# Linear attention by pairs of heads for both tiles, window results sharing rows and one normalisation, in a two-layer attention kernel

## The diff under test

The two tiles' linear scores are made together, and heads 2k and 2k+1 side by side: new stacks qlin and klin hold the even head in rows 0 to 63 and the odd head in rows 64 to 127, and one matmul gives a pair's 128 by 256 scores. B.lin is then four pieces in place of two for each tile, and B.lpv runs once per batch element with 256 columns. The window product B.pv is made per block of 64 columns, even and odd head added up in the same 32 output rows (the value tile vw has zeros where the other head's columns are), so its result is 128 by 256 where it was 128 by 512. B.o transposes the window and the linear result into one bank, with the two layouts alike; B.lo is gone. B.norm is one reciprocal and one multiply; the 1e-6 is added as the bias of ScalarE's copy of the linear result. Four DMAs per batch element are added (qlin, klin) and one short one goes away. ORDER is another list. The masks' copy for four heads is replaced by a broadcast operand.

```diff
-    A.xT:0 C.q0:0 B.lin0:0 B.lin1:0 B.s0:0 B.s1:0 A.qk:0 B.d0:0 A.rest:0 A.enc:0 P.v0:1 B.d1:0 C.q1:0 P.v1:1
-    L.load:0 C.t0:0 C.q0:1 C.s0:0 A.emid:0 B.s2:0 B.lpv:0 B.lin0:1 A.load:0 B.lin1:1 C.t1:0 C.d0:0 B.d2:0 C.e0:0
-    A.mid:0 B.s3:0 A.elo:0 B.t0:0 C.n0:0 B.d3:0 B.t1:0 A.lo:0 C.s1:0 B.t2:0 B.s0:1 C.d1:0 C.t0:1 B.d0:1
-    B.t3:0 B.s1:1 C.e1:0 A.w0:0 A.w1:0 C.q1:1 A.vw:0 B.pv:0 C.p0:0 A.w2:0 B.d1:1 C.n1:0 B.s2:1 B.t0:1
-    C.s0:1 C.t1:1 B.d2:1 B.lo:0 B.o:0 C.d0:1 B.t1:1 B.norm:0 B.lpv:1 B.s3:1 C.p1:0 C.s1:1 B.t2:1 C.e0:1
-    B.d3:1 C.d1:1 C.e1:1 P.v2:1 C.n0:1 C.n1:1 P.k0:0 C.y:0 B.t3:1 P.k1:0 B.lo:1 A.rd:0 C.fin:0 B.pv:1
-    C.p0:1 B.cT:0 B.o:1 B.norm:1 C.p1:1 B.op:0 L.norm:1 C.y:1 B.cT:1 P.v3:1 B.op:1 K.vo:1 B.xT:0 K.kT:1
-    C.fin:1 A.hi:0 B.xT:1
+    A.xT:0 C.q0:0 C.q1:0 B.lin0:0 B.lin1:0 B.lin2:0 B.s0:0 B.s1:0 P.v0:1 B.d0:0 B.d1:0 A.qk:0 A.rest:0 C.t0:0
+    C.q0:1 B.lin3:0 A.enc:0 B.t0:0 C.s0:0 B.s2:0 C.t1:0 C.d0:0 A.mid:0 A.emid:0 A.lo:0 C.e0:0 B.s3:0 L.load:0
+    B.d2:0 A.elo:0 A.load:0 B.d3:0 B.lpv:0 C.q1:1 P.v1:1 B.t1:0 A.vw:0 C.s1:0 C.n0:0 A.hi:0 B.t2:0 B.t3:0
+    C.d1:0 C.e1:0 C.t0:1 B.s0:1 B.s1:1 C.n1:0 A.w0:0 B.pv:0 B.d0:1 C.t1:1 C.p0:0 B.d1:1 C.s0:1 B.s2:1
+    C.d0:1 B.d2:1 B.s3:1 B.t0:1 B.t1:1 C.p1:0 C.s1:1 B.d3:1 B.t2:1 B.o:0 A.w1:0 C.d1:1 C.e0:1 C.e1:1
+    C.n0:1 C.n1:1 P.k0:0 B.t3:1 B.norm:0 L.norm:1 P.v2:1 P.k1:0 C.y:0 B.pv:1 C.p0:1 B.cT:0 C.p1:1 B.o:1
...
+    B.norm:1 A.w2:0 A.rd:0 B.op:0 C.fin:0 C.y:1 B.cT:1 P.v3:1 B.xT:0 B.op:1 K.kT:1 K.vo:1 C.fin:1 B.xT:1
...
-        kst = two("kst", [128, H0, T + S], BF16)
-
-        vw = two("vw", [128, NJ, H0, NVO])
+        kst = two("kst", [128, H0, T], BF16)
+        qlin, klin = two("qlin", [128, PAIRS, T], BF16), two("klin", [128, PAIRS, 2 * S], BF16)
+
+        vw = two("vw", [128, NJ * 2 * PAIRS * 3 * VC + NVO - 2 * VC])
...
                             else:
-                                sp.dma_start(kst[p][r, :, :], ki[:, :, :]).then_inc(a_st[p], 16)
+                                sp.dma_start(kst[p][r, :, :], ki[:, :, 0:T]).then_inc(a_st[p], 16)
+                        for e in range(2):
+                            r = slice(64 * e, 64 * e + KR)
+                            of_e = lambda a: a.rearrange("r (k e) c -> e r k c", e=2)[e]
+                            sp.dma_start(qlin[p][r, :, :], of_e(qi)).then_inc(a_lin[p], 16)
+                            sp.dma_start(klin[p][r, :, S * e:S * e + S], of_e(ki)[:, :, T:T + S]).then_inc(a_lin[p], 16)
...
-                    if name in ("B.lin0", "B.lin1"):
-                        i = int(name[-1])
-                        if i == 0 and j == 0:
-                            pe.wait_ge(a_st[p], b.same(7 * 16, 7 * 16))
-                        for k in range(4):
-                            for e in range(2):
-                                h = 2 * (4 * i + k) + e
-                                last = mm(r[64 * e:64 * e + 64, 128 * k:128 * k + 128], kst[p][0:KS, h, T:T + S],
-                                          qst[p][0:KS, h, j, :, :].rearrange("r e t -> r (e t)"), start=True, stop=True)
+                    if name in ("B.lin0", "B.lin1", "B.lin2", "B.lin3"):
+                        i = int(name[-1])
+                        if i == 0:
+                            pe.wait_ge(a_lin[p], b.same(4 * 16, 4 * 16))
+                        for k in range(2):
+                            last = mm(r[:, T * k:T * k + T], klin[p][0:KS, 2 * i + k, :], qlin[p][0:KS, 2 * i + k, :],
+                                      start=True, stop=True)
                         last.then_inc(ring_filled[bank], 1)
...
-                        for h in range(H0):
-                            n, q = h // 4, slice(NVO * (h % 4), NVO * (h % 4) + NVO)
-                            last = mm(r[q, 128 * n:128 * n + 128], vw[p][:, j, h, :], pt[:, h, :], start=True, stop=True)
+                        for n, e, o in itertools.product(range(2), range(2), range(2)):
+                            for g in range(4):
+                                k = 4 * n + g
+                                at = ((2 * j + e) * PAIRS + k) * 3 * VC + VC * o
+                                last = mm(r[NVO * g:NVO * g + NVO, 128 * n + W * e:128 * n + W * e + W], vw[p][:, at:at + NVO],
+                                          pt[:, 2 * k + o, W * e:W * e + W], start=o == 0, stop=o == 1)
...
                     if name == "B.lpv":
-                        drained(pe, ring_drained, st, "B.lin0", j, own=bank)
-                        drained(pe, ring_drained, st, "B.lin1", j, own=bank)
+                        for i in range(4):
+                            drained(pe, ring_drained, st, f"B.lin{i}", j, own=bank)
                         for k in range(PAIRS):
                             n, q = k // 4, slice(NVO * (k % 4), NVO * (k % 4) + NVO)
-                            last = mm(r[q, 128 * n:128 * n + 128], vbd[p][:, k, :], wt[:, k, :], start=True, stop=True)
+                            last = mm(r[q, T * n:T * n + T], vbd[p][:, k, :], wt[:, k, :], start=True, stop=True)
...
                     if name == "B.o":
+                        if j == 0:
+                            drained(pe, ring_drained, st, "B.lpv", 0, own=bank)
+                        for n in range(2):
+                            tr(r[:, 128 * n:128 * n + 128], lT[:, n, j, :, :].rearrange("c e t -> c (e t)"), ident[:, :])
                         drained(pe, ring_drained, st, "B.pv", j, own=bank)
-                        for n in range(4):
-                            last = tr(r[:, 128 * n:128 * n + 128], oT[:, n, :], ident[:, :])
-                        last.then_inc(ring_filled[bank], 1)
-                    if name == "B.lo":
-                        drained(pe, ring_drained, st, "B.lpv", j, own=bank)
                         for n in range(2):
-                            last = tr(r[:, 128 * n:128 * n + 128], lT[:, n, :], ident[:, :])
+                            last = tr(r[:, 256 + 128 * n:256 + 128 * n + 128], oT[:, n, :], ident[:, :])
                         last.then_inc(ring_filled[bank], 1)
...
                         filled_before(act, ring_filled, st, "B.o", j)
-                        cp(oT[:, :, :].rearrange("c n t -> c (n t)"), r).then_inc(ring_drained[bank], 1)
+                        cp(oT[:, :, :].rearrange("c n t -> c (n t)"), r[:, 0:256]).then_inc(ring_drained[bank], 1)
                     if name == "B.lpv":
                         act.wait_ge(ring_filled[bank], fill)
-                        filled_before(act, ring_filled, st, "B.lo", j)
-                        cp(lT[:, :, :].rearrange("c n t -> c (n t)"), r[:, 0:256]).then_inc(ring_drained[bank], 1)
+                        filled_last(act, ring_filled, st, "B.o", 1)
+                        for n in range(2):
+                            last = nc.scalar.activation(lT[:, n, :, :, :].rearrange("c j e t -> c e j t"),
+                                                        r[:, T * n:T * n + T].rearrange("c (e j t) -> c e j t", e=2, j=NJ),
+                                                        ACT.Identity, bias=eps_col[:, :])
...
                     if name == "B.norm":
-                        (win_bank, win_fill), (lin_bank, lin_fill) = st.ring("B.o", j), st.ring("B.lo", j)
+                        bank, fill = st.ring("B.o", j)
+                        heads = ring[:, bank, :].rearrange("t (x c) -> t x c", c=NVO)[:, :, 0:2 * VC].rearrange("t x (o d) -> t x o d", d=VC)
+                        dve.wait_ge(ring_filled[bank], fill)
+                        v.reciprocal(rden[:, :, :].rearrange("t a (k o) -> t (a k) o", o=2), heads[:, :, :, HD0]).then_inc(b_rden, 1)
                         filled_before(dve, ring_filled, st, "B.cT", j)
-                        lin = ring[:, lin_bank, 0:NVO * PAIRS].rearrange("t (k c) -> t k c", c=NVO)[:, :, 0:2 * HD0 + 2]
-                        lin = lin.rearrange("t k (e d) -> t k e d", e=2)
-                        win = ring[:, win_bank, :].rearrange("t (h d) -> t h d", d=NVO)
-                        dve.wait_ge(ring_filled[lin_bank], lin_fill)
-                        v.tensor_scalar(den[:, 0, :].rearrange("t (k e) -> t k e", e=2), lin[:, :, :, HD0], 1e-6, None, ALU.add)
-                        dve.wait_ge(ring_filled[win_bank], win_fill)
-                        for e in range(2):
-                            q = slice(64 * e, 64 * e + 64)
-                            last = v.tensor_copy(den[q, 1, :], win[q, :, 9 * e + HD0])
-                        last.then_inc(b_den, 1)
-                        dve.wait_ge(b_den, b.tile(2, j, 1))
-                        v.reciprocal(rden[:, :, :], den[:, :, :]).then_inc(b_den, 1)
-                        dve.wait_ge(b_den, b.tile(2, j, 2))
-                        for e in range(2):
-                            rd = rden[:, 0, :].rearrange("t (k e) -> t k e", e=2)[:, :, e:e + 1]
```

(91 more changed lines are left out.)

12 lines of the change are left out of this document (3 added, 9 removed), and 1 row of the table RING.

## What the kernel has to compute

```python
q_phi = taylor_feature_map(q @ Wqf)
k_phi = taylor_feature_map(k @ Wkf)
kv_state = jnp.einsum('bshf,bshd->bhfd', k_phi, v)
k_state = k_phi.sum(axis=1)
linear_out = jnp.einsum('bthf,bhfd->bthd', q_phi, kv_state)
normalizer = jnp.einsum('bthf,bhf->bth', q_phi, k_state)[..., None]
linear_out = (linear_out / (normalizer + EPS_DEN)).reshape(B, T_dec, D_MODEL)
scores = jnp.einsum('bthd,bshd->bhts', q, k_win) * (1.0 / math.sqrt(hd))
allowed = (j <= i) & (j >= i - WINDOW)
probs = jax.nn.softmax(jnp.where(allowed, scores, jnp.finfo(scores.dtype).min), axis=-1)
window_out = jnp.einsum('bhts,bshd->bthd', probs, v_win).reshape(B, T_dec, D_MODEL)
combined = jnp.concatenate([linear_out, window_out], axis=-1)
return residual + combined @ Wout
```

## Where the time went without the edit

| what | before |
|---|---|
| median of 3 runs | 681.38 us (681.19 to 682.7) |
| the profiled execution: own time, span | 683.75 us, 681.9 us |
| busy over the span: TensorE matmul (PE), VectorE (DVE), ScalarE (ACT), GpSimd (POOL) | 601.0, 598.5, 343.7, 244.9 us |
| chain that ended last, by engine | DVE 68%, PE 13%, issue 10% |
| DVE, the 1e-6 added to the linear denominators (L869) | 32 of 165 ns (5.3 us) |
| PE, linear scores L537 (bf16, 64 output rows, 128 columns) | 512 records, 20.8 us |
| PE, linear scores times values L558 (fp32, 128 columns) | 512 records, 20.7 us |
| PE, idle before L537 until the stacks have come from DRAM | 6.3 us |
| the same piece (DVE L771 of C.q0, tile 0) in two successive steps | starts at 313.93 and 350.91 us |

### Profiler output for the unedited kernel

One profiled execution on the slowest core, in us unless ns is written; L12 is line 12 of the kernel. 1 busy time (PEld: TensorE's weight loads), 2 busy tenths in 40 slices (PEclk: granted clock), 3 DMA queues, 4 the chain that ended last, 5 costly groups with the idle time before them and its releaser, 6 DMA issues.

```text
span 681.9 us, 16717 instructions
## 1 busy us (share of the span) xinstructions
PE 601.0 (88%) x6077; PEld 501.7 (74%) x6077; DVE 598.5 (88%) x1560; ACT 343.7 (50%) x713; POOL 244.9 (36%) x283
## 2 busy tenths in 40 slices
PE   1637899999999999999999999999999999999975
PEld 0525677886878777886878777886878777887854
DVE  6428898999989998999989998999989998999873
ACT  1214554654646554654646554654646554655532
POOL 7102133334243433334242433344242433344343
PEclk9999999999999999999999999999999999999998
DMA  4181726253635326253635326253635326251010
GB/s 131 52 173 46 125 67 105 70 82 84 102 81 91 62 70 105 74 78 83 103 79 92 62 70 106 74 77 84 102 83 85 66 64 111 60 81 40 6 37 8
DMA packets 126518, 54.05 MB, mean 79 GB/s; under 512 B 83046, under 2 KB 123238, under 8 KB 125670
## 3 DMA queue, kind: packets, MB, share of 16 engines
q1 hardware_dynamic: 126438, 52.99, 39.9%
HBM read 28.32 MB, written 16.25 MB: 65 GB/s over the span
## 4 chain that ended last, share of the span: by engine, by line
DVE 68%; PE 13%; issue 10%; SPq 3%; ACT 2%; POOL 2%; DMA 1%; DVEq 0%; POOLq 0%; ACTq 0%
DVE mx L852 10%; DVE pw L859 9%; DVE qb L777 6%; DVE mx L912 6%; DVE qa L771 5%; DVE pex L919 5%; DVE lsum L926 4%; PE ring L621 3%; DVE lo L817 2%; DVE comb L885 2%; PE ring L551 2%; DVE xs L796 1%; PE ring L613 1%; DVE rest L813 1%; DVE rden L876 1%
## 5 line engine op out<-in xcount | busy, mean ns | idle before, releaser
L994 POOL TENSOR_TENSOR qa<-qa,qb 128x512 f32<-128x512 f32 x64 | 81.4, 1277 | 163.8 <-DVE qb L777 163.8
L999 POOL TENSOR_TENSOR pex<-pex,rsum 128x512 f32<-128x512 f32 x64 | 66.2, 1045 | 144.4 <-DVE rsum L929 144.1
L709 ACT ACTIVATE pt<-ring 128x512 f32<-128x512 f32 x128 | 74.1, 602 | 36.3 <-PE ring L544 36.3
L852 DVE TENSOR_REDUCE mx<-ring 128x4 f32<-128x512 f32 x128 | 85.1, 675 | 3.1 <-PE ring L527 2.6
L859 DVE TENSOR_TENSOR pw<-ring,mx 128x512 f32<-128x512 f32 x128 | 86.5, 676 | 1.1
L544 PE MATMUL ring<-ident,pw 128*128 128x128 f32 x512 | 75.7, 274 | 0.2 <-DVE pw L859 0.2
L621 PE MATMUL ring<-vo,pT 128*128 128x128 f32 x512 | 65.1, 281 | 7.2 <-DVE kb L777 4.0
L621 PEld LDWEIGHTS ring<-vo,pT 128*128 128x128 f32 x512 | 61.5, 195 | 10.6 <-DVE kb L777 5.3
L606 PEld LDWEIGHTS ring<-kbd,qT 128*128 128x128 f32 x512 | 67.3, 192 | 2.0
L606 PE MATMUL ring<-kbd,qT 128*128 128x128 f32 x512 | 67.4, 275 | 0.0
L544 PEld LDWEIGHTS ring<-ident,pw 128*128 128x128 f32 x512 | 57.9, 141 | 2.1 <-DVE pex L919 1.5
(11 more groups left out here) (163 smaller groups left out, 1381.1 us busy)
## 6 DMA issues: line engine op xcount, KB each, us to landing
vo<-vpair SPq DMA_DIRECT2D x32, 256.0 KB, 3.5
kst<-stack SPq DMA_DIRECT2D x16, 480.0 KB, 7.0
qst<-stack SPq DMA_DIRECT2D x64, 96.0 KB, 4.2
kst<-stack SPq DMA_DIRECT2D x16, 288.0 KB, 4.8
stack<-hi SPq DMA_DIRECT2D x48, 80.0 KB, 2.1
stack<-hi SPq DMA_DIRECT2D x48, 64.0 KB, 2.0
stack<-mid SPq DMA_DIRECT2D x32, 80.0 KB, 2.1
xa<-in_x SPq DMA_DIRECT2D x16, 128.0 KB, 2.3
```

The lines of the kernel that those rows point to most:

```text
L709: nc.scalar.activation(pt[:, 4 * g:4 * g + 4, :].rearrange("r h t -> r (h t)"), r, ACT.Exp, scale=float(HD0) ** -0.5).then_inc(ring_draine ...
L852: v.tensor_reduce(out=mx[:, 4 * g:4 * g + 4], in_=r.rearrange("t (h r) -> t h r", r=128), axis=AX.X, op=ALU.max).then_inc(b_max, 1)
L994: g.tensor_tensor(out=qa[:, i, :], in0=qa[:, i, :], in1=qb[:, i, :], op=ALU.add).then_inc(c_qr, 1)
L999: g.tensor_tensor(out=pex[:, i, :].rearrange("t (h s) -> t h s", s=S), in0=pex[:, i, :].rearrange("t (h s) -> t h s", s=S), in1=rs, op=ALU ...
```

## Measured

New time over old: 0.966, so faster.

The kernel after takes 658.49 us (median of 4 runs, 657.2 to 661.5) against 682.04 us before (4 runs, 681.19 to 683.25): a ratio of 0.966, with a 95% interval of 0.9622 to 0.9697. The profiled execution took 658.06 us and spans 656.2 us.

A forecast was written before the change was run, and what follows sets the result against it. VectorE and TensorE were taken to bound the kernel together, TensorE alone once VectorE is relieved. About 0.9 us gained in each of 16 steps, 14 us, gave 667 us, range 653 to 681 us.

The forecast's parts named there:

- VectorE's saving: Normalisation on VectorE: 56.9 us become 11.3 of reciprocals and 13.2 of multiplies; about 32 us and 2 of waits go, 2.1 a step.
- TensorE's sum: All TensorE work: savings on transposes, linear product and linear scores against a dearer window product; busy time stays at about 600 us.
- the window product: On TensorE, 2048 records of 64 columns for 1024 of 128: 25 to 30 ns each where 34, adding 15 to 25 us.
- the transposes of the linear result: On TensorE, the transposes of the linear result's second copy were to go, saving 12.2 us.
- The linear product: On TensorE, 20.7 us before, to become fewer and wider matmuls; estimated 5 us saved.
- the linear scores: On TensorE, 20.8 us before, to become fewer and wider matmuls; estimated 4 us saved.
- TensorE becomes the bound, and the step can shrink only by half of TensorE's idle time, 0.9 us: Each of 16 steps: TensorE idles 5.5% or 2 us waiting for VectorE; half, near 0.9 us, is gained, 14 us in all.
- the forecast's 37 us: The length of one step of the kernel before, taken as about 37 us (351 minus 314).
- The way to the other side: Window records staying at 34 ns add 35 us to TensorE, 14 net; linear stacks land last; near 690 us. Chance of slower 0.12.

## Review

### Why the prediction was right, and where its reasons were not

The forecast was 667 us with 653 to 681 as its range; the kernel took 658.5 us. Way and range held. The size was 14 us where 23.5 were measured, and two of its steps failed.

**The main cause.** The kernel is 3.4% faster because a shorter normalisation (24.4 us of VectorE's time where it took 56.9) and an order of pieces that lets this saving through came together, on rewritten pieces that the order was made for (60 a step in the ring of PSUM banks, where there were 63). With the new order and the new pieces the shorter normalisation is worth 14.5 us by the medians and 12.4 by the ratios; with the normalisation alone shortened the kernel took 680.0 us, 3.5 less than before. The new order is worth 16.8 us by the medians and 15.7 by the ratios: with every instruction of the change but the old order the kernel took 675.3 us (ratio 0.989). With the new order on the old pieces it took 703.2 us (1.028), and with the short normalisation as well 686.7 us (1.005), 16.5 less; the two kernels that shorten the normalisation on the old pieces leave the linear result out of their output. In these kernels the engines' queues, whose order is fixed, wait for one another. With the normalisation alone shortened, VectorE's waits in the stretch from 160 to 580 us grew from 16.5 to 34.5 us, while its busy time fell at the rate of 15 us for such a stretch (328.3 to 315.5 us in 350): what was saved was waited away. In the kernel after, a steady step is 1.86 us shorter and VectorE's work in it 1.82 us less, so here the saving comes through whole. With the new order on the old pieces TensorE waited 18.2 us for a bank that the linear result held until its normalisation. The new pieces alone, in the old order and with the old normalisation, were not run, and what they give by themselves is not shown.

**VectorE's saving, right.** Forecast: 56.9 us of normalisation become 24.5. Measured: 13.6 for the multiplies and 10.8 for the reciprocals, 24.4.

**TensorE's sum, wrong.** The forecast had the window product cost 15 to 25 us more, since a record of half the columns would still need 25 to 30 ns (2048 such records less the old 34.6 us make 17 to 27). It needed 17 ns, half of before, and the group went from 34.6 to 35.2 us. The other terms were too large. The forecast took off 12.2 us for the transposes of the linear result; those all stay (12.2 us before and after), and what goes is half of the window result's, from 19.6 to 12.3 us, 7.3 saved. A group of four had 0.61 us and one of two has 0.38, not half: the starts lie 110 ns apart, and the 273 ns of the last one count once in either. The linear product saved 3.6 and not 5, the linear scores 0.3 and not 4. TensorE's busy time was to stay at 600 us and fell to 573.6. The groups that the change rewrote give 10.6 of those 27.4 us. Between the old and the new list with the same instructions there are ten more, of which 3.0 are 32 matmuls in the first 40 us that ran at another granted clock; in ten steady steps the two differ by 3.6 us. The remaining seven were not followed up. The Trainium skill, "TensorE: Matmul & The Clock Gate", section "Back-to-back issue gap", gives a floor of about 25 ns from one matmul of 64 columns or fewer to the next. The trace does not show that floor between matmuls that write to different sets of 32 output rows, side by side: four of them start about 7 ns apart, and 35.2 us over 2048 records is 17 ns each. On one and the same set of rows they start 56 ns apart, above the floor, and with 128 columns 109 ns.

**"TensorE becomes the bound, and the step can shrink only by half of TensorE's idle time, 0.9 us", wrong.** A steady step shrank by 1.86 us, but only 0.36 of it came out of TensorE's idle time; 1.50 came out of its busy time, which was to stay. That 1.86 is near the 2 us of idle time that the forecast halved is luck. That idle time, 5.5% of a stretch, was read as waiting for VectorE, which no row showed: of the 21.9 us of waits that TensorE has between 160 and 580 us before, 10.0 end on VectorE, 8.5 on ScalarE and 3.4 on GpSimd. The busy share of 94% was taken for an engine at its limit. With 64 transposes put back, 7.0 us of busy time, the kernel took 660.0 us and had the same ratio as the kernel after, so TensorE was not at its limit there. VectorE's relief was taken to count up to a limit that TensorE sets, and what decided how much of it counted was the order: 3.5 us in the old order, 16.5 in the new one on the same old pieces, 14.5 in the new one on the new pieces. The forecast priced the pieces and never the order. The step itself is longer than the forecast's 37 us: steps of 37.0 and 39.7 us alternate before, 38.3 on average.

**The way to the other side, not seen in the steady steps.** Linear stacks that land last did cost something, but once: the first linear scores start at 49.7 us after and at 45.5 before, and TensorE waits 12.0 us for them where it had waited 6.3 (1.6 of the difference is that TensorE was done earlier with what stands ahead). The mark of the fourth stage A stands at 159.45 us after and 160.33 us before, so the first part gained only 0.9 us. Later steps have no such wait.

**What stays open.** Which moves in the list do it was not separated. The two q projections moved to the front of the step may help (TensorE's wait for GpSimd's addition is 7.8 us with the new pieces in the old order and 2.9 in the new), but no kernel had that move alone. The visible waits of TensorE fell by 7.0 us in a stretch in which the order was worth about 11.5 us (75.01 less 72.92 per two steps); the rest is in its busy time and was not traced. Nor was the slower run of old pieces in the new order separated further: another placement of the linear result's transposes might have avoided its wait, so how much of the gain hangs on there being fewer pieces is not shown.

### What to carry to other kernels

In a kernel of engines with fixed queues, price a saving together with the order: work saved on an engine that has most of the chain may be worth little until the next waits are moved too (3.5 us of time for 25.8 of VectorE's here), and the same list can gain 2% on one set of pieces and lose 3% on another. A busy share of 94% on TensorE, with modelled ends, does not prove an engine at its limit; put a known dose of work back and see whether the time follows. Where results share a ring of banks, ask of each piece which one stands a full ring earlier, and who drains it: one such pair cost 18.2 us here. Compare busy times between marks in steady steps, since the first and last stretches can run at another granted clock.

### What the hardware showed that was not expected

Column count is the price of a narrow matmul even at 64 columns, where four write to 32 output rows each side by side: 1024 records of 128 columns took 34.6 us and 2048 of 64 took 35.2, with weights of 32 columns loaded for each.

The subtraction of the bf16 parts (lo from rest and mid, 128x512, all in SBUF) takes 682 ns in the kernel after and had a median of 1198 ns before. In the timeline of before it starts while GpSimd multiplies in SBUF, as 14 of its 16 do; the two that do not took 679 and 693 ns:

```profile
325.36 1.05 POOL L999 TENSOR_TENSOR pex<-pex,rsum 128x512 f32<-128x512 f32 x1 [2.68 <-DVE rsum L929]
...
325.75 1.20 DVE L817 TENSOR_TENSOR lo<-rest,mid 128x512 bf16<-128x512 f32 x1
```

The instruction is the same, and with the old order put back its mean is 1133 ns again, while with the new order on the old pieces it took 681 to 694 ns each time, so the order moved it out of GpSimd's way: 7.2 us of VectorE's time over 16 of them. The reverse happened to the small instruction ms (128x2), from a mean of 189 ns to 619, 6.9 us in all. In the kernel after, 14 of the 16 start while GpSimd works and end 22 to 29 ns after GpSimd's instruction, after 658 to 753 ns; the other two took 169. With VectorE's work put back none falls beside GpSimd, and the mean is 159 ns. The Trainium skill, "SBUF — State Buffer", section "Who interferes with whom", says that a VectorE instruction with two SBUF inputs contends with a GpSimd instruction that reads SBUF, as they share a read interface; for the subtraction the trace agrees (about 1197 ns beside GpSimd's multiply, 679 to 693 without).

In the profiled run of the kernel after the granted clock fell to 0.50 (1.2 GHz) in the stretch from 37 to 50 us, where TensorE was busy 0.95 of 13 us while it waited for klin. Its length and the engines' busy time (PE, PEld, DVE, ACT, POOL), granted clock, DMA share, GB/s:

```profile
37.00:42.00 5.00, 0.67 (x3) 0.18 (x1) 0.00 (x0) 0.00 (x0) 0.00 (x0) 0.50 0.83 124
42.00:50.00 8.00, 0.28 (x2) 0.22 (x3) 0.00 (x0) 0.00 (x0) 0.00 (x0) 0.50 1.24 180
```

This is no mark of the change. The trace of the kernel before has no clock reading ahead of 61.8 us, where a view prints 1.00, and its matmuls say that the clock was at the lower level earlier still: 32 of them between 30 and 37 us took 417 ns each for the most part, where the kernel after, with a reading of full clock there, took 272. In the run with 64 transposes put back the reading falls to 0.50 at 31.9 us, and the same matmuls go from 272 to 417 ns in that stretch. A clock of 1.00 in a stretch without a reading is not a measurement.
